# Adapters, experts and gated layer in one block behind one weight stream, in a kernel of four chained layers

**Profile.** How to read it: one execution, slowest core, us unless ns; L and a number is a source line. 1 busy time by engine, 2 the same in 40 slices (tenths; PEclk the granted TensorE clock), 3 DMA queues, 4 the chain that set the end, 5 groups by cost and what they waited for, 6 DMA issues and landing times. The chain is left out here.

```text
span 1909.5 us, 27243 instructions
## 1 busy us (share of the span) xinstructions
PE 1786.6 (94%) x9657; PEld 1534.8 (80%) x9657; DVE 1246.9 (65%) x2492; ACT 887.7 (46%) x2200; POOL 841.6 (44%) x831
## 2 busy tenths in 40 slices
PE   3999999999999999999999977996999957998998
PEld 3888888888888888888888866884888845877876
DVE  8788888888888888888888866644433335322322
ACT  5566666666666666666665644422101013322321
POOL 5776777777777777777777713200000002000000
PEclk9999999999999999999999998997699978997998
DMA  7333333333333333333322215412211031210210
GB/s 254 114 107 90 106 97 104 102 96 104 98 105 92 105 100 102 107 90 106 97 90 87 66 50 200 157 45 88 89 44 44 0 137 36 80 49 17 82 55 22
DMA packets 58486, 172.67 MB, mean 90 GB/s; under 512 B 14161, under 2 KB 14801, under 8 KB 54273
## 3 DMA queue, kind: packets, MB, share of 16 engines
q1 hardware_dynamic: 40608, 126.15, 19.3%
q0 software_dynamic: 17760, 45.02, 8.3%
HBM read 164.80 MB, written 6.31 MB: 90 GB/s over the span
## 5 line engine op out<-in xcount | busy, mean ns | idle before, releaser
L448 ACT ACTIVATE att_pt<-att_ps 128x512 fp32r<-128x512 f32 x320 | 191.3, 598 | 305.9 <-PE att_ps L339 305.8
L323 PE MATMUL att_ps<-att_w,att_x_pk 128*128 128x512 f32 (+1 forms) x1536 | 303.1, 347 | 24.6 <-DVE att_w L550 17.9
L550 DVE TENSOR_TENSOR att_pt<-att_ps,att_pt 128x512 fp32r<-128x512 f32 x320 | 220.8, 690 | 133.0 <-ACT att_pt L448 132.7
L288 POOL DMA_INDIRECT att_v_raw<-in_v_cache,att_idx_all x256 | 263.0, 1027 | 77.9 <-issue 77.9
L332 PE MATMUL att_ps<-att_kt,att_qt 128*128 128x320 f32 x1536 | 288.3, 323 | 3.8 <-DVE att_qt L550 3.8
L345 PE MATMUL att_ps<-att_pt,att_v 128*128 128x512 f32 x960 | 279.8, 400 | 3.5 <-DVE att_pt L550 3.5
L288 POOL DMA_INDIRECT att_k_raw<-in_k_cache,att_idx_all x256 | 251.3, 982 | 71.9 <-issue 68.5
L323 PEld LDWEIGHTS att_ps<-att_w,att_x_pk 128*128 128x128 f32 x1536 | 238.8, 192 | 52.8 <-issue 20.3
L332 PEld LDWEIGHTS att_ps<-att_kt,att_qt 128*128 128x128 f32 x1536 | 227.9, 190 | 4.2 <-DVE att_qt L550 4.0
L490 ACT ACTIVATE att_prob<-att_prob,att_low 128x640 f32<-128x640 f32 x256 | 211.2, 825 | 23.4 <-DVE att_low L634 23.1
L634 DVE CUSTOM_DVE_ANT_0 att_prob<-att_ps,att_mask 128x640 f32<-128x640 f32 x256 | 208.5, 814 | 1.4 <-PE att_ps L332 1.4
(11 more groups left out here) (291 smaller groups left out, 2642.9 us busy)
## 6 DMA issues: line engine op xcount, KB each, us to landing
att_x_pk<-x_scr SPq DMA_DIRECT2D x62, 512.0 KB, 3.8
att_mask<-mask_scr SPq DMA_DIRECT2D x64, 320.0 KB, 3.6
att_w_raw<-in_w_all SPq DMA_DIRECT2D x56, 320.0 KB, 3.0
y<-in_w SPq DMA_DIRECT2D x20, 768.0 KB, 4.3
mid_m_raw<-in_mask SPq DMA_DIRECT2D x8, 1024.0 KB, 4.8
moe_e_raw<-in_w_exp SPq DMA_DIRECT2D x8, 1024.0 KB, 4.8
att_k_raw<-in_k_cache,att_idx_all POOLq DMA_INDIRECT x256
att_v_raw<-in_v_cache,att_idx_all POOLq DMA_INDIRECT x256, 2.8
```

The costliest lines, as they stand in the source:

```text
L288: pool.indirect_dma_start(out=raw[:, t % 2, k, :], out_offset=None, in_=rows, in_offset=bass.IndirectOffsetOnAxis(ap=idx_all[:, t, k:k + 1 ...
L323: mm = pe.matmul(ps[:, out:out + n], x_pk[:, t % 2, a, k, :], weights(t, b, col + k * n, n), start=(i == 0 and k == 0), stop=(i == 2 and k ...
L448: act.activation(out, src, ACT.Copy).then_inc(done, 1)
L550: dve.tensor_tensor(out, src, high.bitcast(F32), ALU.subtract).then_inc(done, 1)
```

**Timings so far.**

| what | value |
|---|---|
| median of 3 executions | 1909.21 us (1908.73 to 1910.03) |
| the profiled execution's own time | 1911.26 us |
| span of its profile | 1909.5 us |
| TensorE busy, mean granted clock | 1786.6 us (94%), 0.958 |
| VectorE, ScalarE, GpSimd busy | 1246.9, 887.7, 841.6 us |
| moved by DMA | 172.67 MB, mean 90 GB/s |

**Reference program.**

```python
x = x + L0_ffn(L0_cond(x, ...))          # attention over a paged cache, int8 linear
x = x + L1_ffn(L1_cond(x, ...))          # signed masks, shared and picked LoRA
x = x + L2_ffn(L2_cond(x, ...))
x = x + L3_ffn(L3_cond(x, ...))

# L2_cond: one adapter matrix (512x512) for each batch, picked by id
return jnp.einsum('bsi,boi->bso', x, weight[adapter_ids])
# L2_ffn: 8 experts (512x512 each), every one computed, the best 2 weighted
gate_logits = jnp.einsum('bsh,he->bse', x, gate_w)
top_vals, top_idx = jax.lax.top_k(gate_logits, 2)
expert_out = jnp.einsum('bsh,eho->bseo', x, expert_w)
out = jnp.einsum('bseo,bse->bso', expert_out, w_e)
# L3_cond: gated layer of width 1376, each of the three products with a LoRA picked by batch
act = jax.nn.silu(gate) * up
down = lora_add(jnp.einsum('bnf,hf->bnh', act, W_down), act, A_down, B_down)
# L3_ffn: base product, and 4 routed LoRA experts of rank 8
alpha = jax.nn.softmax(jnp.log(prior + EPS) + logits / GAMMA, axis=-1)
return y + jnp.einsum('bteo,bte->bto', contribs, alpha)
```

**Change tried.**

`middle` keeps three phases; it still gathers the first two adapters, into a buffer `raw` that now outlives the block. The adapter phase, `experts` and `gated` become one block, `tail`. All its large weights (adapters 2 to 7, experts 0 to 7, 20 chunks of the gated layer) go through the two slots of `raw`, and a slot is loaded again when VectorE has taken its low part. The adapter product of a batch, the transposes of its result and its gate logits run interleaved. The transposes and splits of the LoRA matrices are put between the products of experts 1 to 4, and the transposes of the new state into expert 7. Loops of hardware are unrolled, and TensorE begins the second half's first three chunks before the first half's down LoRA, router and base product are done. `number_of(k)` is the number of the weight chunk that belongs to compute chunk k. Removed bodies are not repeated here.

```diff
-PHASES = 4
+PHASES = 3
-def middle(nc, ctx, sems, io, ident, xs, y):
+def middle(nc, ctx, sems, io, ident, xs, y, l_raw, ids_row):
...
         pool.wait_ge(act_wk, 1)
         pool.wait_ge(dve_wk, 1)
         adapter(1)
-        for b in range(2, NB):
-            pool.wait_ge(act_wl, b - 1)
-            pool.wait_ge(dve_wl, b - 1)
-            adapter(b)
+        for b in range(2):
+            pool.wait_ge(a_land[b], 16)
 
...
-def experts(nc, ctx, sems, io, ident, xs, y):
...
-def gated(nc, ctx, sems, io, ident, xs, y):
...
+def tail(nc, ctx, sems, io, ident, xs, y, raw, ids_row):
...
+    ct = sb("ct", [P, NB, 2, CH, P], F32R)
+    we = sb("we", [P, 2, 2, DD], F32R)
...
+    def number_of(k):
+        return k - k // CHUNKS
...
+        for e in range(EXPERTS):
+            sp.wait_ge(w_lo, NB + e - 1)
+            sp.dma_start(raw[:, e % 2, :], io["w_exp"][e]).then_inc(e_land[e % 2], 16)
...
+        for m in range(2 * FC):
+            if m < 2:
+                sp.wait_ge(w_lo, NB + EXPERTS - 1 + m)
+            else:
+                sp.wait_ge(d_lo, (m - 1) * 2)
+            sp.dma_start(raw[:, m % 2, 0:CW], io["w3"][m % FC]).then_inc(w3_land[m % 2], 16)
...
+        def adapter(b):
+            pool.wait_ge(w_lo, b - 1)
+            pool.indirect_dma_start(out=raw[:, b % 2, :], out_offset=None, in_=io["w_adapt"],
+                                    in_offset=bass.IndirectOffsetOnAxis(ap=ids_row[:, b:b + 1], axis=0)).then_inc(a_land[b % 2], 16)
+        for b in range(2, NB):
+            adapter(b)
+        pool.wait_ge(idx_ready, 2)
+        pool.indirect_dma_start(out=g[:, :], out_offset=None, in_=io["lora3"],
...
+        def adapted(b):
+            pe.wait_ge(x_lo, b + 1)
+            pe.wait_ge(w_lo, b + 1)
+            need(pe, h_cp, b - 1)
...
+        for b in range(NB):
+            if b + 2 < NB:
+                turn(b + 2)
+            adapted(b)
+            if b >= 1:
+                turn_h(b - 1)
+            if b >= 2:
+                gates(b - 2)
+        turn_h(NB - 1)
+        gates(NB - 2)
+        gates(NB - 1)
+        def product(e, b):
+            if b == 0:
+                pe.wait_ge(w_lo, NB + e + 1)
+            if e >= 1:
+                pe.wait_ge(e_acc, (e - 1) * NB + b + 1)
+            elif b < 2:
+                pe.wait_ge(x_lo, NB)
+            elif b < 4:
+                pe.wait_ge(h_cp, NB)
...
+                pe.wait_ge(g_cp, NB)
+            if e == 1 and b >= 6:
+                pe.wait_ge(a_lo, b - 5)
+            if e == 2 and b >= 4:
+                pe.wait_ge(r_lo, 1)
+            if e == 2 and b >= 5:
+                pe.wait_ge(d_cp, 5)
...
+        def turn_d():
+            pe.wait_ge(e_acc, 2 * NB)
...
+        def turn_x(b):
+            pe.wait_ge(e_acc, (EXPERTS - 1) * NB + b + 1)
...
+        def lora_in(h):
             pe.wait_ge(a_lo, 2)
...
+        for e in range(EXPERTS):
             for b in range(NB):
+                product(e, b)
+                if e == 1 and b == 0:
+                    turn_a()
+                if e == 2 and b == 0:
+                    turn_d()
+                if e == EXPERTS - 1 and b >= 2:
+                    turn_x(b - 2)
+        lora_in(0)
+        turn_x(NB - 2)
+        turn_x(NB - 1)
+        lora_in(1)
+        def gate_up(k):
+            h, m = k // CHUNKS, number_of(k)
+            n = P if full(k) else FL
+            if full(k):
+                pe.wait_ge(gu_lo, m * 2 + 2)
+            for i, (out_bank, done, free) in enumerate(((PG, g_mm, silu_r), (PU, u_mm, a_r))):
+                if k:
+                    pe.wait_ge(free, k)
+                else:
+                    pe.wait_ge(xt_lo, i + 1)
...
+        def down(k):
+            first, last, m = k % CHUNKS == 0, not full(k), number_of(k)
+            n = FL if last else P
+            pe.wait_ge(as_lo, k + 1)
+            if not last:
+                pe.wait_ge(d_lo, m * 2 + 2)
+            if first:
+                pe.wait_ge(t_lo, 4)
+                need(pe, out_add, k // CHUNKS * HT)
...
+        for k in range(CHUNKS + 1):
+            gate_up(k)
+            if k >= 1:
+                down(k - 1)
+        gate_up(CHUNKS + 1)
+        lora_down(0)
+        gate_up(CHUNKS + 2)
+        base(0)
+        down(CHUNKS)
+        down(CHUNKS + 1)
+        for k in range(CHUNKS + 3, LAST + 1):
+            gate_up(k)
+            down(k - 1)
+        down(LAST)
+        lora_down(1)
+        base(1)
+    Z_STEPS = 8
...
+        def weights(k):
+            if 2 <= k < NB:
+                act.wait_ge(a_land[k % 2], 16 * (k // 2))
+            if k >= NB:
+                act.wait_ge(e_land[k % 2], 16 * ((k - NB) // 2 + 1))
+            if 2 <= k < NB + 2:
+                act.wait_ge(pe_p, k - 1)
+            if k >= NB + 2:
+                act.wait_ge(e_mm, (k - NB - 1) * NB)
+            hi(we[:, k % 2, 0, :], raw[:, k % 2, :], w_hi)
...
+        for b in range(NB):
+            if b + 2 < NB:
+                turned(b + 2)
+            act.wait_ge(pe_p, b + 1)
+            need(act, h_t, b - 1)
+            hi(h2[:, b % 2, :], bank(2 + b % 2), h_cp)
+            weights(b + 2)
+            if b >= 1:
+                turned_h(b - 1)
+        turned_h(NB - 1)
...
+        hi(wb[:, 0, :], wb_raw, last_hi)
+        weights(NB + 2)
+        for i in range(2):
+            act.wait_ge(a_t, i + 1)
+            hi(at3[:, i, 0, :], bank(6 + i), a_hi)
...
+        for b in range(NB - 2):
+            to_x(b)
+        lora_t(0)
+        lora_t(1)
+        to_x(NB - 2)
+        to_x(NB - 1)
+        lora_t(2)
+        lora_t(3)
...
+        def chunk(k):
+            if full(k):
+                split_d(number_of(k))
+            silu(k)
+            if ahead_of(k) is not None:
+                split_gu(ahead_of(k))
+            product_hi(k)
...
+        for k in range(CHUNKS + 1):
+            chunk(k)
+        lora_td(0)
+        chunk(CHUNKS + 1)
+        down_hi(0)
+        silu(CHUNKS + 2)
+        routed(0)
+        split_d(number_of(CHUNKS + 2))
+        split_gu(ahead_of(CHUNKS + 2))
+        product_hi(CHUNKS + 2)
+        for k in range(CHUNKS + 3, 2 * CHUNKS):
+            chunk(k)
+        lora_td(1)
+        down_hi(1)
+        routed(1)
...
+        for b in range(NB):
+            if b + 2 < NB:
+                turned(b + 2)
+            if b == 3:
+                rows_of()
+            if b >= 2:
+                gated(b - 2)
+            weights(b + 2)
+            if b >= 1:
+                turned_h(b - 1)
+        turned_h(NB - 1)
+        gated(NB - 2)
...
+        for e in range(EXPERTS):
+            for b in range(NB):
+                gather(e, b)
+                if e == 0 and b == 2:
+                    dve.wait_ge(last_hi, 3)
+                    lo(l_gu[:, 1, :], l_raw, l_gu[:, 0, :], last_lo)
+                    lo(l_d[:, 1, :], ld_raw, l_d[:, 0, :], last_lo)
+                if e == 0 and b == 4:
+                    lo(wb[:, 1, :], wb_raw, wb[:, 0, :], last_lo)
+                if e == 1 and b == 2:
+                    for i in range(2):
+                        dve.wait_ge(a_hi, i + 1)
+                        lo(at3[:, i, 1, :], bank(6 + i), at3[:, i, 0, :], a_lo)
...
+                if e == 3 and b == 1:
+                    dve.wait_ge(gs_hi, 2)
+                    lo(bd[:, 1, :], g[:, G_BD:G_BD + D_MODEL], bd[:, 0, :], last_lo)
+                    lo(l_b[:, 1, :], g[:, 2 * FC * P:2 * FF], l_b[:, 0, :], gs_lo)
+                if e == 4 and b == 1:
+                    choose()
+                if e == EXPERTS - 1 and b == 2:
+                    dve.wait_ge(act_ln, 1)
+                    dve.wait_ge(own_half, 2)
+                    link(dve.tensor_tensor(prior[:, :], prior[:, :], chosen[:, 0, :], ALU.add))
+                    split_gu(0)
+                if e == EXPERTS - 1 and b >= 3:
+                    to_x(b - 3)
...
+        for k in range(CHUNKS + 1):
+            chunk(k)
+        lora_td(0)
+        chunk(CHUNKS + 1)
+        down_lo(0)
+        times(CHUNKS + 2)
+        routed(0)
+        split_d(number_of(CHUNKS + 2))
+        split_gu(ahead_of(CHUNKS + 2))
+        product_lo(CHUNKS + 2)
+        for k in range(CHUNKS + 3, 2 * CHUNKS):
+            chunk(k)
+        lora_td(1)
+        down_lo(1)
+        routed(1)
...
+        raw = whole.enter_context(nc.sbuf_tensor("raw", [P, 2, DD], F32))
+        ids_row = whole.enter_context(nc.sbuf_tensor("ids_row", [P, NB], I32))
+        layer(middle, xs, y, raw, ids_row)
+        layer(tail, xs, y, raw, ids_row)
-        layer(middle, xs, y)
-        layer(experts, xs, y)
-        layer(gated, xs, y)
```

More of the change, by code:

```diff
@@ L1335, in gated @@
     l_a = sb("l_a", [FL, 2, P], F32R)
-    w_raw = y[:, 0:2 * CW].rearrange("p (a n) -> p a n", a=2)
-    sg, a_f = (y[:, 2 * CW + i * HALF:2 * CW + (i + 1) * HALF] for i in range(2))
     wb = sb("wb", [P, 2, DD], F32R)
@@ L1340, in gated @@
     lbs = sb("lbs", [ZC, 2, D_MODEL], F32R)
+    a_s = sb("a_s", [P, 2, 2, HALF], F32R)
```

(155 more changed lines are left out.)

882 lines of the change are left out of this document (310 added, 572 removed).

**Estimate beforehand.** TensorE was taken to set the pace from 1284 us on, idling at the seams. Savings of 27 (adapters and gates), 35 (seam before the gated layer) and 9 us (between halves) sum to 71 us, giving 1838 us, range 1822 to 1856.

**Outcome.** Run time went down by 3.1%.

The changed kernel takes 1849.17 us (1847.28 to 1851.0, 4 executions) against 1908.97 us for the kernel before on the same chip. The ratio is 0.9687, with a 95% interval of 0.9671 to 0.9704: 60 us or 3.1% faster. The forecast was 1838 us with a range of 1822 to 1856 us. The profiled execution took 1848.6 us, with a span of 1846.8 us and a mean granted clock of 0.974.

The account below looks back on a forecast made before the run.

Parts of the forecast that it names:

- The seam before the gated layer: Between experts and first gated product: 33.6 us idle goes but for about 2, clock gives 3; 35 us gained.
- The step that failed: Adapters and gates: eight weight loads at 10.6 us per two set the pace; 82.4 us become 55, 27 us less.
- The second step that failed: Seam between the gated layer's halves, 7.7 us idle at clock 0.78: overlap saves about 9 us with the clock.
- The way to a slower kernel: Thin gate products keep the clock low through half the expert stage: about 88 us more, near 1926 us; slower 0.04.

**Why the prediction was right in direction and range, with one term too large and one right for another reason.**

**The main cause: TensorE stopped waiting between the experts and the gated layer.** From the end of the linear LoRA layer to the end of the kernel 625.9 us passed before and 563.8 us after. TensorE's idle time in it fell from 72.1 us to 31.7 us, 40.4 us of the 62.1 us gained, and 30.8 us of these lie in the experts with the seam behind them, where 33.6 us of idle time became 2.8 us. In the adapter and gate stage it was only 4.3 us less, in the two halves of the gated layer 5.3 us. The other 21.7 us are the same matmuls in less busy time, nearly half of it (10.4 us) in the adapter and gate stage; the mean granted clock rose from 0.90 to 0.94. The gate's 12 products of 8 columns show the clock at work: 2.70 us a batch when they ran in a stretch of their own at a clock of 0.52, and about 1.50 us for the five batches that ran between adapter products. The last three batches, behind waits of 4.39 and 2.55 us, took about 2.7 us each again. The Trainium skill, in "TensorE: Matmul & The Clock Gate", section "HAM oscillation — how this bites in real kernels", describes bursts of matmuls with waits between them that fall back to the lower clock; here the first 12 gated products took 2.88 us in the changed kernel, which does not wait for them, and 5.41 us in a run that put their weight's split back and so waited 4.29 us, which agrees.

**The seam before the gated layer: right, 34.7 us where 35 were forecast.** The prediction kept TensorE's 22.0 us of work, part of it inside the experts, and let the 33.6 us of idle time go but for 2 us. Measured, 30.8 us of idle time went, and 3.9 us of busy time, where 3 us were expected from the clock. The waits of TensorE in that stretch before the change add up to it (us in total, times, longest):

```profile
PE glu_ps L1614 <- DVE glu_w_b L1734: 13.6, 1, 13.6
PE glu_ps_a L1416 <- DVE glu_xt L1487: 11.8, 3, 10.3
PE glu_ps_a L1422 <- DMA glu_g<-in_lora,glu_idx: 6.6, 1, 6.6
PE glu_ps_a L1416 <- PEq L70: 1.6, 1, 1.6
```

Only 6.6 us of it waited for the gather of the LoRA matrices. 25.4 us waited for VectorE, but VectorE was not busy all that time. Ahead of the transposed state its queue held the index arithmetic, for which VectorE itself waited 8.5 us until the small row loads had landed. Ahead of the first gated weight it held the splits of the last chunk and the base weight, and then it waited 3.3 us for ScalarE, which had not begun on that weight before its next block started.

```profile
DVE glu_ids_f L1491 <- DMA glu_bb<-in_b_base: 8.5, 1, 8.5
DVE glu_w_gu L1734 <- ACT glu_w_b L1681: 3.3, 1, 3.3
```

The block's start in itself cost TensorE little, 1.8 and 1.6 us at the two starts before and 2.1 us at the one that is left. Two runs undo one side each. With the gather and the LoRA transposes put back behind the experts the kernel took 1853.43 us, 0.28% above the changed kernel by ratios; the seam grew by 11.1 us, and 7.6 us came back in the stages before it, 3.9 of them because the gather no longer slowed the first experts' loads. With most of the state's transposes and the split of the first gated weight put back it took 1856.72 us, 0.34% above, and the seam grew by 8.0 us. Both intervals overlap the changed kernel's, so it is the seam's length that shows the effect. The seam shrank by 39.0 us in all (55.6 to 16.6), so neither part carries it alone, and the two together undo 19.1 us; 8.2 us of the 39.0 are TensorE's own work, which went into the experts or ran faster. That the rest went with the early row loads, the base splits and the block start was read from the two traces and not run.

**The step that failed: the length of the adapter and gate stage.** The prediction gave it 55 us, from a cycle of 10.6 us for two weight loads through the two raw slots, each used 5.4 us after its issue. It took 67.7 us, so 14.7 us were gained and not 27. The step counted the weight stream as if it had the DMA engines for itself. The new block issues 1.6 MB at its start, the base weight and the weights of the last chunk, and gathers 2.9 MB of LoRA matrices just ahead of the loads of experts 0 and 1. Adapter 2 was then used 7.8 us after its issue and expert 0 after 10.1 us. With these transfers held back behind the loads of the first three experts, the stage took 59.4 us and the kernel 1839.34 us, a ratio of 0.9642 against 0.9687. Of the 8.3 us in the stage 3.4 us were idle time and 4.9 us busy time at a better clock (0.91 instead of 0.80). With the gather alone moved away the stage was 3.9 us shorter, so by subtraction the early loads cost the other 4.4 us. The Trainium skill, in "DMA: Bandwidth & Descriptors", section "Issuing engines are not separate DMA queues", says that transfers issued by different engines run on the same DMA engines and interleave. By that rule the gather issued by GpSimd slows the load issued by SyncE, and the trace agrees: the first experts' loads took 8.8 us to landing beside the gather and 5.0 us with the transfers held back (medians).

The rest of that miss is order. ScalarE and VectorE split the next weight before the transposed result of the batch before, so one late weight holds back the gates. Reversing that alone took 3.4 us off the stage, and adding it to the held-back transfers 1.2 us (58.2 us, kernel 1835.46 us, ratio 0.9622). In the stage's length late transfers are the larger cause, 8.3 us against 3.4 us; the times of the whole kernel do not part the two. The remaining 3 us above the forecast look like clock: with both edits TensorE idled 9.9 us, 3.6 us less than with the transfers alone, but was busy 48.4 instead of 45.9 us at a clock of 0.82 instead of 0.91. With that shorter busy time the stage would have taken an estimated 55.8 us. Why the clock differed between the two runs was not tested, so how much of the 8.3 us the clock would have given without the held-back transfers stays open; in the three profiles with the stage unchanged its clock was 0.78 to 0.80.

**The second step that failed, hidden by its size: the two halves.** The prediction expected 9 us from overlapping the first half's tail with the second half's start; 12.7 us were gained. With the halves one after the other again, in the same unrolled block, the two halves took 299.2 us against 310.7 us before and 298.0 us with the overlap. Overlap is worth 1.2 us in the profile, and 3.4 us by ratios whose intervals overlap. The stretches of that run against before are 113.0 and 117.5 us for the first half, 34.7 and 36.9 us for the seam, 151.5 and 156.3 us for the second half with its end. Each half starts better, as its first weights are split ahead. At the second half's start TensorE no longer waits 2.5 us, and its first 12 products take 4.56 instead of 5.14 us; at the first half's start they take 2.88 instead of 5.48 us. Besides, a full chunk takes 10.20 us where it took 10.39 us, both at a clock of 1.00, which over 20 chunks is an estimated 3.8 us. These add up to 9.5 of the 11.5 us. Why a chunk got shorter was not run; the loops are unrolled, but other things changed there too.

So it is partly luck that the time fell into the range. For the halves the prediction's own reason, the overlap, is worth 1.2 us in the profile. Without the 11.5 us that it had no reason for, the kernel would have ended near an estimated 1861 us, above the range's upper end of 1856 us.

**The way to a slower kernel did not happen.** It had the clock stay at the lower level through half of the expert stage. The last 24 gate products did run slowly (5.28 us), but the expert stage behind them ran at 0.99.

**What to carry to other kernels.**

Merging blocks pays by the waits that it removes at their seams, so add up TensorE's idle time there, and ask for each wait what the engine that it waits for was itself waiting for. Here TensorE's waits name VectorE for 25.4 us and a DMA for 6.6 us, but inside the first VectorE stood 8.5 us for small row loads. When preparation is moved earlier, list the transfers that it brings into the new stage by size: a 2.9 MB gather and 1.6 MB of loads, meant to hide ahead of the experts, landed on the one stage that lived on its loads, and issuing them 17 and 47 us later gave 8.3 of the 12.7 us that were missing. A gain near the expected size does not confirm its mechanism; the overlap of the halves had to be undone to see that it was worth little.

**What the runs showed of the hardware that was not expected.**

Before the change VectorE's subtractions at the start of the gated layer were slow while GpSimd added the bias to the state (its row spans 1592.42 to 1603.96 us). The timeline of the kernel before:

```profile
1595.24 1.97 DVE L1734 TENSOR_TENSOR glu_w_gu<-y,glu_w_gu 128x1024 fp32r<-128x1024 f32 x1 [3.34 <-ACT glu_w_b L1681]
1597.14 1.48 DVE L1734 TENSOR_TENSOR glu_w_b<-glu_g,glu_w_b 128x256 fp32r<-128x256 f32 x1
1598.54 1.76 DVE L1734 TENSOR_TENSOR glu_w_d<-y,glu_w_d 128x512 fp32r<-128x512 f32 x1
1600.22 1.37 DVE L1734 TENSOR_TENSOR glu_w_a<-glu_adt,glu_w_a 128x128 fp32r<-128x128 f32 x1
```

In the changed kernel, where GpSimd's additions are over by then, the same forms take 1.22, 0.42, 0.69 and 0.29 us, so they were 0.75, 1.06, 1.07 and 1.08 us longer; the extra time does not grow with the size:

```profile
1551.14 0.69 DVE L1654 TENSOR_TENSOR tl_at<-raw,tl_at 128x512 fp32r<-128x512 f32 x1
1551.75 0.29 DVE L1654 TENSOR_TENSOR tl_w_a<-y,tl_w_a 128x128 fp32r<-128x128 f32 x1
...
1554.24 1.22 DVE L1654 TENSOR_TENSOR tl_we<-raw,tl_we 128x1024 fp32r<-128x1024 f32 x1 [2.20 <-ACT tl_w_b L1480]
1555.38 0.42 DVE L1654 TENSOR_TENSOR tl_w_b<-tl_g,tl_w_b 128x256 fp32r<-128x256 f32 x1
```

The amount is no constant: in the changed kernel a subtraction of two SBUF tiles of 128x512 that starts at 1539.37 us, while GpSimd adds from 1538.47 to 1541.42 us, takes 0.92 us, only 0.23 us more. And subtractions that read one operand from PSUM are not slowed: in the run with the transposes put back, six of 128x512 (`tl_ct<-tl_ps,tl_ct`) take 3.68 us together in the middle of six of GpSimd's additions. That the two engines hinder each other is read from their overlap in time; no run isolates it. The Trainium skill, in "GPSIMD Engine Reference", section "1. Specifications", says that GpSimd shares its SBUF interfaces with VectorE and that VectorE's instructions with two SBUF inputs contend there; these subtractions read two SBUF tiles, and the trace agrees.
